# Earlier maxima row, later projection, earlier feed-forward pieces and dummy matmuls in the opening of an adaLN transformer block

### Which function is being tuned?

```python
mod = (_silu(L0_c) @ L0_wmod).reshape(B, 6, 1, -1)
sa, ca, ga, sb, cb, gb = (mod[:, i] for i in range(6))      # |ga|, |gb| at least 0.25
h = _layernorm(x) * (1 + ca) + sa
x = x + ga * attention(h)            # q, k, v = h w_qkv + b; softmax(q k / 4) v; w_o + b_o
h = _layernorm(x) * (1 + cb) + sb
w = top_p(softmax(h @ router_w.T), 0.9)
out = sum(w[:, e] * ((silu(h @ gate_w[e].T) * (h @ up_w[e].T)) @ down_w[e].T) for e in range(8))
return x + gb * out
```

### Which lines change?

On the DMA queue the second batch's row of maxima is sent before the third batch's stacked queries and keys instead of after them. On VectorE the maxima of the second batch come ahead of turning back the first batch's attention output and of its projection's eviction; on TensorE the first batch's output projection comes behind the second batch's last scores, and the value product of the third behind its first scores. The first batch's second normalisation, its transposes and its split in halves move from iteration 3 into the opening, and its eight pieces run in slots 0 to 7 of iteration 3 instead of slots 2 to 7 of it and 0 and 1 of the next. 48 dummy matmuls (`keep_running`) are put into the opening, in bank 5. On ScalarE the second expert's weights are split ahead of the third batch's values, and its down weights later.

```diff
         def piece_of(c, slot):
+            if first_time(c, 3):
+                return (c.at(-3), slot)
+            if first_time(c, 4) and slot < 2:
+                return (c.at(-5), slot)
             return (c.at(-3), slot - 2) if slot >= 2 else (c.at(-4), slot + 6)
...
                 write_queries(third)
                 write_keys(third)
+                write_maxima(second)
                 stack(third)
-                write_maxima(second)
                 store_residual(first)
...
                                        ALU.mult).then_inc(s["weighed_ready"], 1)
+            def feed_forward_low(b):
+
+                wait(pool, s["h2h_ready"], b.n + 1)
+                pool.tensor_tensor(h2l[:, :, bass.ds(S * b.n, S)], h2T[:, :, :], h2h[:, :, bass.ds(S * b.n, S)],
+                                   ALU.subtract).then_inc(s["h2l_ready"], 1)
+
             def queries_low(b):
...
                 hidden_low(q, 0)
                 divided(b2, 0)
-                if b3.real:
-                    wait(pool, s["h2h_ready"], b3.n + 1)
-                    pool.tensor_tensor(h2l[:, :, bass.ds(S * b3.n, S)], h2T[:, :, :], h2h[:, :, bass.ds(S * b3.n, S)],
-                                       ALU.subtract).then_inc(s["h2l_ready"], 1)
+                if b3.real and not first_time(b3, 0):
+                    feed_forward_low(b3)
                 if ahead.real:
                     inverse_deviation(mv1, ve1, rs1, nb1, 1, ahead.n)
...
                 inverse_deviation(mv2, ve2, rs2, nb2, 2, 0)
                 input_low(fourth)
+                feed_forward_low(first)
             first_batches()
...
                 wait(act, s["scr_written"], 64 * b.n - 64)
                 act.activation(kh[:, b.par, :, :], k32[:, :, :], ACT.Copy).then_inc(s["kh_ready"], 1)
+
+            def feed_forward_input(b):
+
+                wait(act, s["t2_done"], b.n + 1)
+                wait(act, s["h2l_ready"], b.n)
+                if b.n == 0:
+                    act.wait_ge(s["modv_ready"], 4)
+                    act.wait_ge(s["gates_ready"], 2)
+                modulated(h2T, misc[1], 1, b.n, "h2T_ready")
+                wait(act, s["h2T_ready"], 2 * (b.n + 1))
+                act.activation(h2h[:, :, bass.ds(S * b.n, S)], h2T[:, :, :], ACT.Copy).then_inc(s["h2h_ready"], 1)
             def first_high():
...
                 input_high(third)
                 exponentials_of(first, 3)
-                attention_high(first, 0)
                 values(second)
                 normalise(xn1, rs1, nb1, 1, xa[:, 1, :, :], 3)
+                attention_high(first, 0)
                 queries(third)
                 queries_high(third)
...
                 attention_high(first, 1)
                 keys_high(third)
-                values(third)
                 for j in range(IJ):
                     split_piece(1, j)
-                split_dn(1, 1)
+                values(third)
                 exponentials_of(second, 0)
                 input_turned(fourth)
+                normalise(xn2, rs2, nb2, 2, xr[:, 0, :, :], 0)
                 input_high(fourth)
+                feed_forward_input(first)
                 exponentials_of(second, 1)
+                split_dn(1, 1)
             def iteration(q):
...
                 hidden_high(b1, 7)
                 tanh_piece(q, 0)
-                if b3.real:
-                    if first_time(b3, 0):
-                        act.wait_ge(s["gates_ready"], 2)
+                if b3.real and not first_time(b3, 0):
                     normalise(xn2, rs2, nb2, 2, xr[:, b3.par, :, :], b3.n)
                 hidden_high(q, 0)
-                if b3.real:
-
-                    wait(act, s["t2_done"], b3.n + 1)
-                    wait(act, s["h2l_ready"], b3.n)
-                    if first_time(b3, 0):
-                        act.wait_ge(s["modv_ready"], 4)
-                    modulated(h2T, misc[1], 1, b3.n, "h2T_ready")
-                    wait(act, s["h2T_ready"], 2 * (b3.n + 1))
-                    act.activation(h2h[:, :, bass.ds(S * b3.n, S)], h2T[:, :, :], ACT.Copy).then_inc(s["h2h_ready"], 1)
+                if b3.real and not first_time(b3, 0):
+                    feed_forward_input(b3)
                 if q.real:
                     queries(q)
...
                 modulation(1)
                 maxima_of(first, 2)
+                maxima_of(first, 3)
                 queries_spread(second)
-                maxima_of(first, 3)
                 maxima_kept(first, 5)
                 maxima_of(second, 0)
...
                     split_gu(0, j + 1, j)
                 split_dn(0, 0)
-                turned_back(first, third, 0)
                 split_weights(1, wo_l, wop32, wo_h)
                 split_weights(2, wr_l, wr32, wr_h)
                 output_bias()
+                maxima_of(second, 1)
+                turned_back(first, third, 0)
                 turned(first, 1)
-                maxima_of(second, 1)
+                maxima_of(second, 2)
                 turned_back(first, third, 1)
-                maxima_of(second, 2)
                 queries_spread(third)
+                maxima_of(second, 3)
                 dve.wait_ge(s["bov_ready"], 1)
                 projected(first)
-                maxima_of(second, 3)
                 maxima_kept(second, 5)
                 maxima_of(third, 0)
...
                 mm.then_inc(s[done], 1)
-            def keep_running(count):
+            def keep_running(which, count):
                 for _ in range(count):
-                    pe.matmul(bank[:, 4, D:2 * D], wq_h[:, 0, 0:P], wq_h[:, 0, P:P + D], start=True, stop=True)
+                    pe.matmul(bank[:, which, D:2 * D], wq_h[:, 0, 0:P], wq_h[:, 0, P:P + D], start=True, stop=True)
             def query_or_key(b, which):
...
                 scores_transposed_of(first, 3)
                 weighted_values(third, 2)
+
+                pe.wait_ge(s["exp_done"], GROUPS)
+                scores_of(second, 1)
                 weighted_values(third, 3)
-
-                scores_of(second, 1)
                 pe.wait_ge(s["hh_ready"], 3)
                 pe.wait_ge(s["hl_ready"], 3)
                 pe.wait_ge(s["v_ready"], 2 * TT)
                 query_or_key(third, 0)
+                pe.wait_ge(s["bov_ready"], 1)
+                keep_running(5, 4)
+                scores_of(second, 2)
                 query_or_key(third, 1)
-                scores_of(second, 2)
+                keep_running(5, 5)
+                scores_of(second, 3)
+                keep_running(5, 3)
                 pe.wait_ge(s["k32_ready"], 6)
                 pe.wait_ge(s["wsplit_l"], 5)
                 projection(first)
-                scores_of(second, 3)
-                pe.wait_ge(s["q32_ready"], 6)
-                value(third)
                 pe.wait_ge(s["max_done"], 2 * GROUPS)
                 pe.wait_ge(s["bov_ready"], 1)
                 maxima_turned(second, 5)
                 scores_of(third, 0)
+                pe.wait_ge(s["q32_ready"], 6)
+                value(third)
+                pe.wait_ge(s["nm_ready"], 2)
+                keep_running(5, 4)
                 pe.wait_ge(s["xn1_ready"], 4 * TT)
                 pe.wait_ge(s["proj_ready"], 1)
...
                 pe.wait_ge(s["max_done"], 2 * GROUPS + 1)
                 scores_transposed_of(second, 0)
+                keep_running(5, 12)
                 pe.wait_ge(s["exp_done"], GROUPS + 1)
                 scores_of(third, 1)
+                keep_running(5, 10)
+                pe.wait_ge(s["xn2_ready"], TT)
+                pe.wait_ge(s["hT_ready"], 8)
+                transpose_tiles(7, xn2, "t2_done")
                 pe.wait_ge(s["max_done"], 2 * GROUPS + 2)
                 scores_transposed_of(second, 1)
+                keep_running(5, 10)
             def iteration(q):
...
                 weighted_values(q, 0)
                 weighted_values(q, 1)
-                ln2_transposed()
+                if not first_time(q, 3):
+                    ln2_transposed()
                 q_or_k(0)
```

More of the change, by code:

```diff
@@ L1938, in first_batches @@
                 pe.wait_ge(s["wq_hi"], 1)
-                keep_running(12)
+                keep_running(4, 12)
                 pe.wait_ge(s["hl_ready"], 1)
@@ L1944, in first_batches @@
                 query_or_key(first, 1)
-                keep_running(7)
+                keep_running(4, 7)
                 scores_of(first, 0)
@@ L1949, in first_batches @@
                 value(first)
-                keep_running(5)
+                keep_running(4, 5)
                 pe.wait_ge(s["xn1_ready"], 2 * TT)
```

### Where does the old version spend its time?

One profiled execution on the slowest core, in us unless ns is written; L12 is line 12 of the kernel. 1 busy time (PEld: TensorE's weight loads), 2 busy tenths in 40 slices (PEclk: granted clock), 3 DMA queues, 4 the chain that ended last, 5 costly groups with the idle time before them and its releaser, 6 DMA issues. The chain is left out here.

```text
span 1283.9 us, 26860 instructions
## 1 busy us (share of the span) xinstructions
PE 1218.9 (95%) x9908; PEld 807.8 (63%) x9908; DVE 998.2 (78%) x1802; ACT 678.4 (53%) x1249; POOL 628.8 (49%) x705
## 2 busy tenths in 40 slices
PE   6749999999999999889999999999999999998997
PEld 5327777777777776665666666566656656665655
DVE  6858888888888886455557778977987897789888
ACT  5557777777777766443444444434534353453342
POOL 4425555565566555444445343335335333536785
PEclk9979999999999999999999999999999999999999
DMA  7422222222222320010001000100010003000122
GB/s 212 150 64 73 77 74 78 76 76 71 73 71 72 113 73 25 9 50 1 1 1 50 1 2 1 51 1 1 1 50 1 1 2 115 1 1 25 58 91 91
DMA packets 81987, 63.68 MB, mean 50 GB/s; under 512 B 7328, under 2 KB 76864, under 8 KB 81728
## 3 DMA queue, kind: packets, MB, share of 16 engines
q1 hardware_dynamic: 81856, 61.95, 16.5%
HBM read 44.99 MB, written 16.81 MB: 48 GB/s over the span
## 5 line engine op out<-in xcount | busy, mean ns | idle before, releaser
L1756 PE MATMUL bank<-h2h,gu_h 128*128 128x256 f16 (+1 forms) x640 | 190.4, 298 | 3.3 <-DVE hT L1591 3.0
L789 POOL TENSOR_TENSOR kst<-q,qst 128x512 f16<-128x512 f32 x80 | 93.2, 1165 | 198.5 <-ACT qst L1160 198.5
L1756 PE MATMUL bank<-h2h,gu_l 128*128 128x256 f16 (+1 forms) x640 | 189.3, 296 | 0.0
L1756 PE MATMUL bank<-h2l,gu_h 128*128 128x256 f16 (+1 forms) x640 | 189.2, 296 | 0.0
L2238 PE MATMUL bank<-dn_h,qst 128*128 128x256 f16 x640 | 174.5, 273 | 1.7 <-DVE acc L1565 1.6
L2238 PE MATMUL bank<-dn_h,kst 128*128 128x256 f16 x640 | 174.4, 273 | 0.0
L2238 PE MATMUL bank<-dn_l,qst 128*128 128x256 f16 x640 | 174.4, 273 | 0.0
L1391 DVE TENSOR_REDUCE mx<-bank 128x8 f32<-128x2048 f32 x64 | 146.3, 2286 | 14.9 <-PE bank L1828 14.6
L1197 ACT ACTIVATE prob<-bank 128x512 f32<-128x512 f32 x80 | 47.9, 598 | 197.6 <-PE bank L2181 197.6
L789 POOL TENSOR_TENSOR kst<-hT,qst 128x512 f16<-128x512 f32 x80 | 94.3, 1178 | 114.0 <-ACT qst L1160 113.8
L879 ACT ACTIVATE prob<-bank 128x2048 f32<-128x2048 f32 x64 | 120.1, 1877 | 55.0 <-PE bank L1852 55.0
(11 more groups left out here) (246 smaller groups left out, 3259.0 us busy)
## 6 DMA issues: line engine op xcount, KB each, us to landing
qst<-q_scratch SPq DMA_DIRECT2D x96, 64.0 KB, 3.0
kst<-k_scratch SPq DMA_DIRECT2D x96, 64.0 KB, 3.0
xa<-in_x SPq DMA_DIRECT2D x16, 256.0 KB, 2.8
staged<-in_gate_t SPq DMA_DIRECT2D x8, 512.0 KB, 4.1
staged<-in_up_t SPq DMA_DIRECT2D x8, 512.0 KB, 5.2
staged<-in_down_t SPq DMA_DIRECT2D x8, 512.0 KB, 6.1
xr<-in_x SPq DMA_DIRECT2D x16, 256.0 KB, 2.7
residual<-xr SPq DMA_DIRECT2D x16, 256.0 KB, 2.2
```

The costliest lines, as they stand in the source:

```text
L789: pool.tensor_tensor(hidw_l[:, j, tokens], hf[half], hidw_h[:, j, tokens], ALU.subtract).then_inc(s["hidw_lo"], 1)
L1756: mm = pe.matmul(dst, w, a, start=(i == 0), stop=(i == len(terms) - 1))
```

### How long did it take before?

| | |
|---|---|
| time, median of 3 (lowest to highest) | 1285.07 us (1284.53 to 1285.08) |
| the profiled execution: time, span | 1285.72 us, 1283.9 us |
| TensorE busy | 1218.9 us (95%) |
| VectorE, ScalarE, GpSimd busy | 998.2, 678.4, 628.8 us |
| mean granted TensorE clock | 0.985 |

### What was predicted before the run?

The prediction took the kernel as bound by waits where the change acts and by TensorE later, from 112 us on. Its terms, 7.7 + 2.6 = 10.3 us less, gave 1274.8 us, range 1271.3 to 1279.0.

### Did it help?

The edit saved 0.63% of the run time.

The change takes 1276.84 us (median of 4, 1275.44 to 1278.28) against 1284.89 us (median of 4, 1284.53 to 1285.08): ratio 0.9937, 95% interval 0.9923 to 0.9951. That is 8.05 us (0.6%) less, and the interval lies clear of 1. Run beside another kernel later it took 1277.39 us against 1285.24 (0.9939, 0.9924 to 0.9955).

What follows compares the result with a forecast made beforehand.

Steps and rivals of the forecast that it cites:

- The second batch's scT start at 63 us and not at 70.6: Opening: the maxima row, sent ahead of the stack and made 2 us sooner, starts the transposed scores 7.6 us earlier.
- The chain behind must keep that: First second-batch scT to iteration 3's slot 1: 15 us after 14.4; dummies' 2.8 us eaten by new waits; net 7.7 less.
- Two pieces run in iteration 3's idle and leave iteration 4: Two pieces of 1.3 us each move from iteration 4, where TensorE is full, into iteration 3's idle: 2.6 us less.
- The 48 dummies lie inside waits: Opening, TensorE: the 48 dummy matmuls cost 5.3 us at full clock, nearly all of it inside waits.
- Rival: Early transposes wait for the residual chain and hold TensorE, dummies at slow clock fall onto the chain: 1289 us; slower 0.03.

### Why the range held, with two terms wrong

The main cause of the measured 8.05 us is the place of the second batch's row of maxima in the DMA queue. With that swap alone in the old kernel the time fell by 5.6 us (1284.58 to 1279.0); with that swap alone undone in the new kernel the time was 1286.05 us, and nothing was left. The forecast of 1274.8 us, 1271.3 to 1279.0, held the 1276.84 us, but one term of its sum was too small and another had the wrong sign. That they partly cancel is luck. Below, each step of the forecast is told in short and then judged; a piece is one gate and up product of an expert, scT the transposed scores.

- *The second batch's scT start at 63 us and not at 70.6.* Right, 62.84 us, for the reason given: the row no longer stands behind twelve DMAs in the queue, and TensorE has other work until it lands. That the time came out so closely is in part luck: the row is made 1.0 us sooner where 2 were forecast, and the scT start 2.7 us behind its issue where 3.4 were counted.
- *The chain behind must keep that; the dummies give back up to 2.8 us, which the new waits eat; from there 15 us to the scT in slot 1 of iteration 3; net 7.7 us.* Mis-sized, and the sum has a slip: 7.6 us from the row less the 0.6 that this stretch grows by is 7.0, not 7.7. The stretch took 14.41 us before, 13.69 in the change and 12.28 with the extra piece of slot 0 taken out of it. The wait for the early second normalisation, 0.29 us, ate little, and the clock was worth most of what I had allowed. Without the 48 dummies the mean granted clock was 0.69 and then 0.82 in place of 1.00, the stretch took 15.97 us, and the kernel 1279.91. Behind the 9.10 us of idle before the change the clock was 0.51; in the change, from 61.5 us on and behind waits of at most 1.5 us, it was 1.00. The Trainium skill ("TensorE: Matmul & The Clock Gate", Part 1) says that the clock gate is set by how busy TensorE has been recently, and that idling throttles it. The traces agree in this stretch.
- *Two pieces run in iteration 3's idle and leave iteration 4, where TensorE is full: 2.6 us less.* This step failed. With the pieces in their old places and all else kept, the kernel took 1274.77 us, the change beside it 1277.39: the move costs about 2 us (1.7 and 2.0 in the two pairs of traces, 2.6 in the medians). It fails at both ends. In iteration 3 the idle was that of the old, slow chain; with the early row and the full clock TensorE itself sets slot 1 (it is busy without a break from 71.50 us to the scT at 76.53), and the piece in slot 0 stands ahead of the weighted values, the query product and the next scT, so that slot 1 starts 1.4 us later (13.69 against 12.28). In iteration 4 a full TensorE did not mean that TensorE alone was the limit: one chain (the second batch's projection eviction, residual on GpSimd, statistics, normalisation on ScalarE, transposes, low half) ended just as the two pieces did. With the pieces there, the normalised input is ready at 103.76 us and its transposes start at 103.91; the low half is ready at 107.58 and its user starts at 107.68. Take the pieces away and TensorE waits for that chain, 1.25 us for the normalised input and 1.20 for the low half, 2.45 of the 2.6 us.
- *The 48 dummies lie inside waits.* Right where it matters: behind each of the last three groups, 32 dummies in all, TensorE still idled (0.55, 0.29 and 1.48 us), so they delayed nothing, and the kernel is faster with all 48 by some 3 us. Not every dummy is shown to pay: from 54 to 60 us, by the end of which the first twelve have run, the mean clock was 0.80, and 1.00 in the kernel without dummies.
- *Rival: slower by transposes that wait for the residual chain as long as the row's DMA did.* Did not happen: TensorE idled 0.29 us for them.

In sum: 7.8 us from the earlier scT and 2.1 from the faster chain make 9.9 where 7.7 were forecast (with the pieces put back the medians differ by 10.5 us, 1285.24 to 1274.77), and the pieces take some 2 back where 2.6 more were forecast.

What stays open: the parts cannot be added up singly. The row's swap alone gives 5.6 us and taking it out costs 9.2. The traces suggest why: with the row late again TensorE idles 7.02 us for it, and the first scT take 1.04 us as in the old kernel, although the dummies are there. No run tests that by itself. How much of the rest the new order of the maxima and the projection, the earlier normalisation and the order on ScalarE hold, and what each group of dummies gives, was not tried.

### What carries over to other kernels?

Look for small transfers that stand in an in-order queue behind many others which nobody needs yet: here one such swap was the condition of the whole gain. Work moved "into idle time" must be weighed against the idle that is left after the other parts of the same change have acted, and work taken from a stage with a 100% busy engine saves only what the next chain in that stage leaves: ask which wait appears. Dummy matmuls can repay themselves, as here, where short waits would otherwise lower the clock ahead of a chain that TensorE is part of.

### What else the runs showed

The same fault stands a second time in the opening, and the change ran into it. It brings the maxima of the *first* batch forward too, but that row is sent behind eight weight loads, and nothing moved them. Timeline before:

```profile
32.20 0.41 DVE L1399 TENSOR_SCALAR nm<-bank 16x256 f16<-16x256 f32 x1 [0.69 <-PE bank L1912]
...
34.20 1.48 SPq L435 DMA_DIRECT2D qst<-nm  x2
...
36.94 0.61 PE L1852 MATMUL bank<-qst,kst 49*128 49x256 f16 x8 [1.42 <-DMA qst<-nm]
```

And after:

```profile
28.77 3.69 SPq L399 DMA_DIRECT2D acc<-in_wo_t  x8
...
28.85 0.41 DVE L1412 TENSOR_SCALAR nm<-bank 16x256 f16<-16x256 f32 x1
...
32.98 1.48 SPq L439 DMA_DIRECT2D qst<-nm  x2
...
36.74 0.70 PE L1865 MATMUL bank<-qst,kst 49*128 49x256 f16 x8 [4.99 <-DMA qst<-nm]
```

The row is made 3.35 us sooner, and its user starts only 0.20 us sooner; TensorE's idle before it grew from 1.42 to 4.99 us. Whether sending this row ahead of the loads would shorten the kernel was not tried. Here from issue to start is 3.8 us. For the second batch's row, where TensorE waited for it, it was 2.7 (sent at 60.98, used at 63.71) to 3.4 us (66.92, 70.28), of which 1.35 is the issue of two DMAs. From the end of the issue to the first use it was 1.4 to 2.3 us in these three cases. The Trainium skill ("DMA: Bandwidth & Descriptors", on the two cost components) gives a fixed cost of about 2.0 us for one DMA, fitted on DMAs that GpSimd issues. These are issued by SyncE, and the 1.4 to 2.3 us measured lie on both sides of that figure. The stacking DMAs, of 64 KB each, land 2.9 us from their issue (median, page after):

```profile
qst<-q_scratch SPq DMA_DIRECT2D x96, 64.0 KB, 2.9
```

The row of 8 KB needs about as long (2.7 to 3.8 us from its issue to its first use), so its bytes are hardly what it costs; the rest of its wait was its place in the queue.
